# Values of the first attention projected token-major, four head blocks at a time; two buffers for the first output projection's weights

## The diff under test

The values are projected with tokens on partitions: the context tile is the stationary operand, and four blocks of value weights side by side (512 columns) are the moving one. One call `value_tile` makes the values of 128 tokens for four blocks in one PSUM bank, with six matmuls, and ACT copies the bank to vnat. Four value tiles are made in the start, four at the end of round 1, and the eight of the second four blocks at the end of round 5. vT, its transposes and the second copy are gone. Value weights come as two loads of 512 KB, the first ahead of x's tiles 4 to 7. The key projection of a round moves ahead of the seventh part of its query projection. The buffers for weight scans go from six to four. The weight blocks of the first output projection alternate between two buffers.

```diff
         ctxnat = at("ctxnat", OT + 16384, [P, BP, C], F32)
-        SCANS = 6
+        SCANS = 4
         wvnat = at("wvnat", OT + 24576, [P, NB, C], F32)
...
         vT = at("vT", SCR, [P, T], F32)
-        vnat = at("vnat", SCR + 4096, [P, BP, P], F32)
+        vnat = [at(f"vnat{i}", SCR + 2048 * i if i < 4 else WB + 12288 + 2048 * (i - 4), [P, 4 * P], F32)
+                for i in range(BP)]
         vself = at("vself", SCR + 4096, [P, BP, HD], F32)
...
         wnat = at("wnat", WB, [P, KD, P], F32)
+        wout_nat = [wnat, at("wout_odd", SCR + 16384, [P, KD, P], F32)]
         wt = [[wboth[:, u, part] for part in range(2)] for u in range(2)]
-        kvnat = at("kvnat", WB + 20480, [P, 2, C], F32)
-        kvt = [at("kvt_hi", WB + 22528, [P, 2, KC, P], F32R), at("kvt_lo", WB + 24576, [P, 2, KC, P], F32R)]
+        knat = at("knat", WB + 20480, [P, C], F32)
+        kwt = [at("kwt_hi", WB + 22528, [P, KC, P], F32R), at("kwt_lo", WB + 24576, [P, KC, P], F32R)]
+        vwt = [at(f"vwt{part}", OT + 57344 + 4096 * part, [P, KC, 4, P], F32R) for part in range(2)]
         ct = [at("ct_hi", CX, [P, KC, T], F32R), at("ct_lo", CX + 8192, [P, KC, T], F32R)]
...
-            def weight_group(g):
-                transpose_group([wnat[:, 4 * g + m, :] for m in range(4)])
-
-            def kv_weight_transposes(t):
-
-                pe.wait_ge(kvnat_in, t * 32 + 32)
-                for s in range(2):
-                    transpose_group([kvnat[:, s, m * P:(m + 1) * P] for m in range(KC)])
+            def weight_group(g, nat=wnat):
+                transpose_group([nat[:, 4 * g + m, :] for m in range(4)])
+
+            def key_weight_transposes(t):
+
+                pe.wait_ge(knat_in, t * 16 + 16)
+                transpose_group([knat[:, m * P:(m + 1) * P] for m in range(KC)])
+
+            def value_weights(group, k):
+                return [wvnat[:, 4 * group + m, k * P:(k + 1) * P] for m in range(4)]
+
+            def value_tile(i, s, n):
+
+                for k in range(KC):
+                    for cp, wp in ((0, 0), (0, 1), (1, 0)):
+                        last = nc.tensor.matmul(pj[s][n][:, :], ct[cp][:, k, i * P:(i + 1) * P], vwt[wp][:, k, :, :],
+                                                start=(k == 0 and cp == wp), stop=(k == KC - 1 and cp == 1))
+                last.then_inc(v_full, 1)
...
                     [ctxnat[:, 2 * g + tt, k * P:(k + 1) * P] for k in range(KC) for tt in range(2)])
-            kv_weight_transposes(0)
+            key_weight_transposes(0)
             keep_clock(8)
             wait_norm()
-            project(0, [k_[:, 1] for k_ in kvt], ct, range(KC), KC)
-            project(1, [k_[:, 0] for k_ in kvt], ct, range(KC), KC)
+            project(1, kwt, ct, range(KC), KC)
             weight_rows_scaled(0)
             tile_transposes(0, 3)
-            wait_groups(groups_made())
-            pe.wait_ge(v_ready, 1)
+            tiles = groups_made()
+            pe.wait_ge(wv_in[0], 16)
+            transpose_group(value_weights(0, 0))
+            spare_group(value_weights(0, 1))
+            value_made = groups_made()
+            wait_groups(tiles)
             project(0, wt[0], xt, range(2), KD, (0,))
+            wait_groups(value_made)
+            pe.wait_ge(k_ready, 1)
+            value_tile(0, 1, 0)
+            value_tile(1, 1, 1)
             tile_transposes(0, 4)
             project(0, wt[0], xt, (4, 5), KD, (0,))
+            value_tile(2, 0, 1)
             tile_transposes(0, 6)
             project(0, wt[0], xt, (7,), KD, (0,))
+            pe.wait_ge(v_ready, 1)
+            value_tile(3, 1, 0)
             wait_groups(tiles)
+            pe.wait_ge(v_ready, 3)
             project(0, wt[0], xt, range(4), KD, (1,))
             weight_group(0)
+            begun = groups_made()
             weight_group(1)
...
-                if attend:
-                    pe.wait_ge(k_ready, t)
-                else:
-                    wait_transposed()
-                    pe.wait_ge(k_ready, t)
+                wait_groups(begun)
+                pe.wait_ge(k_ready, t)
+                if not attend:
+                    pe.wait_ge(v_ready, 4)
+                elif t in (2, NB - 2):
+                    pe.wait_ge(v_ready, 6 if t == 2 else BP + 2)
+                whole = groups_made()
                 q = lambda k: project(u, wt[u], xt, (k,), KD)
                 q(0)
-                kv_weight_transposes(t)
+                key_weight_transposes(t)
+                keys_made = groups_made()
                 q(1)
...
                 q(3)
+                wait_groups(whole)
                 q(4)
                 q(5)
+                if t == 3:
+                    pe.wait_ge(wv_in[1], 16)
+                    for k in range(KC):
+                        transpose_group(value_weights(1, k))
+                pe.wait_ge(q_ready, t)
+                if t in (2, NB - 2):
+                    pe.wait_ge(v_ready, BP if t == 2 else 2 * BP)
+                wait_groups(keys_made)
+                project(1 - u, kwt, ct, range(KC), KC)
                 q(6)
                 next_weights(t)
+                made = groups_made()
                 q(7)
                 weight_group(1)
-                kv_products(t, u)
+                if t in (1, NB - 3):
+                    value_tiles(t, u)
+                return made
...
-            def kv_products(t, u):
-                pe.wait_ge(kv_hi, t * 2 + 2)
-                pe.wait_ge(v_ready, t)
-                keys, values = [[k_[:, s] for k_ in kvt] for s in range(2)]
-                project(1 - u, keys, ct, range(KC), KC)
-                pe.wait_ge(q_ready, t + 1)
-                project(u, values, ct, (0,), KC)
-                value_transposes(0)
-                project(u, values, ct, (1,), KC)
-                value_transposes(1)
-
-            cross_round(1, 1, False)
+            def value_tiles(t, u):
+
+                first, done = (4, 0) if t == 1 else (0, BP)
+                pe.wait_ge(k_ready, t + 1)
+                for i in range(first, BP):
+                    if i == first + 2:
+                        pe.wait_ge(q_ready, t + 1)
+                    if i >= first + 4:
+                        pe.wait_ge(v_ready, done + i - 1)
+                    value_tile(i, 1 - u if i < first + 2 else u, i % 2)
+
+            begun = cross_round(1, 1, False)
             for t in range(2, NB):
-                cross_round(t, t % 2, True)
+                begun = cross_round(t, t % 2, True)
...
+            def wait_out_block(b):
+                if b % 2:
+                    pe.wait_ge(wout_in, 16 * (b // 2 + 1))
+                else:
+                    pe.wait_ge(wnat_in, 16 * (NB + 1 + b // 2))
+
             def output_start(p):
                     if p == 0:
-                        pe.wait_ge(wnat_in, 16 * (NB + 1 + b))
-                        weight_group(0)
-                        weight_group(1)
+                        wait_out_block(b)
+                        weight_group(0, wout_nat[b % 2])
+                        weight_group(1, wout_nat[b % 2])
...
                 sp.dma_start(ctxnat[two * SQ:(two + 1) * SQ, :, :], ctx_pairs[two, 0:SQ]).then_inc(ctx_in, 16)
-            load_w(kvnat[:, 0, :], rows_of(wkv, 0), kvnat_in)
-            load_w(kvnat[:, 1, :], rows_of(wkv, NB), kvnat_in)
+            load_w(knat[:, :], rows_of(wkv, 0), knat_in)
             for i in range(2, 4):
             load_w(flat, rows_of(wq, 0), wnat_in)
+
+            def load_value_weights(group):
+                rows = wkv[(NB + 4 * group) * P:(NB + 4 * group + 4) * P, :]
+                load_w(wvnat[:, 4 * group:4 * group + 4, :], rows.rearrange("(t p) c -> p t c", p=P), wv_in[group])
+
+            load_value_weights(0)
             for i in range(4, TT):
-            load_w(wvnat[:, :, :], wkv[NB * P:2 * NB * P, :].rearrange("(t p) c -> p t c", p=P), wv_in)
+            load_value_weights(1)
...
                 load_w(flat, rows_of(wq, t), wnat_in)
-                sp.wait_ge(kv_hi, t * 2)
-                load_w(kvnat[:, 0, :], rows_of(wkv, t), kvnat_in)
-                load_w(kvnat[:, 1, :], rows_of(wkv, t + NB), kvnat_in)
+                sp.wait_ge(kw_hi, t)
+                load_w(knat[:, :], rows_of(wkv, t), knat_in)
                 for i in scans_in(t):
             def load_wout(t):
-                sp.wait_ge(w_hi, 2 * (NB + t))
-                load_w(flat, rows_of(wout, t), wnat_in)
+                if t == 0:
+                    sp.wait_ge(w_hi, 2 * NB)
+                elif t == 1:
+                    sp.wait_ge(w_scaled, NB)
+                else:
+                    sp.wait_ge(w_hi, 2 * (NB + t - 1))
+                load_w(wout_nat[t % 2][:, :, :].rearrange("p k n -> p (k n)"), rows_of(wout, t),
+                       wout_in if t % 2 else wnat_in)
...
-            def kv_weight_high():
-                for s in range(2):
-                    round_high(kvt[0][:, s, :, :], (KC, P), kv_hi)
```

(86 more changed lines are left out.)

## The program it belongs to

```python
def _L0_xattn_ref(q, latent_kv, Wq, Wkv_expand, Wout):
    B, S, H, NH, L = (2, 1024, 1024, 16, 256)
    HD = H // NH
    qp = q @ Wq.T
    kv = latent_kv @ Wkv_expand.T            # (tokens, 256) @ (256, 2048)
    k, v = jnp.split(kv, 2, axis=-1)
    ...                                      # 16 heads of 64
    scores = jnp.einsum('bhqd,bhkd->bhqk', qh, kh) * inv_sqrt_d
    causal = jnp.tril(jnp.ones((sq, sk), dtype=bool))
    scores = jnp.where(causal, scores, jnp.finfo(scores.dtype).min)
    attn = jax.nn.softmax(scores, axis=-1)
    out = jnp.einsum('bhqk,bhkd->bhqd', attn, vh)
    return out.transpose(0, 2, 1, 3).reshape(b, sq, H) @ Wout.T

x = x + _L0_xattn_ref(_layernorm(x, axis=-1), ctx_512, Wq, Wkv_expand, Wout)
x = x + _L0_attn_ref(_layernorm(x, axis=-1), ...)
x = x + _L0_ffn_ref(_layernorm(x, axis=-1), ...)
```

## Baseline

| | |
|---|---|
| median of 3 executions | 1002.06 us (1001.52 to 1002.14) |
| the profiled execution | 1001.27 us, its span 999.3 us |
| PE busy | 981.7 us, 98% of the span |
| DVE busy | 684.4 us, 68% |
| ACT busy | 525.8 us, 53% |
| POOL busy | 264.7 us, 26% |
| granted TensorE clock | 1.00 of full speed |
| PE busy in 25 to 50 us of the span | 19.93 of 25 us |
| PE busy in 50 to 75 us | 23.78 of 25 us |
| PE busy in 75 to 200 us | 124.30 of 125 us |
| PE busy in 200 to 250 us | 49.29 of 50 us |

### One profiled run, no edit

The page is one execution under the profiler, slowest core; times in us unless marked ns, Lnnn a source line. Parts: engine busy times, 40 slices in busy tenths (PEclk is TensorE's granted clock), DMA queues, the critical chain, the costliest instruction groups (busy, mean ns, idle before and its releaser), DMA issues.

```text
span 999.3 us, 20781 instructions
## 1 busy us (share of the span) xinstructions
PE 981.7 (98%) x8826; PEld 699.6 (70%) x8826; DVE 684.4 (68%) x1141; ACT 525.8 (53%) x912; POOL 264.7 (26%) x136
## 2 busy tenths in 40 slices
PE   8799999999999999999999999999999999999998
PEld 7456666688995555588985444444447999999997
DVE  6645455554375799968988999999977664655501
ACT  4687777431133455552237787787887443433410
POOL 2100000000028110101234556557565322222200
PEclk9999999999999999999999999999999999999999
DMA  9345341011210532323325234233336545546331
GB/s 284 138 135 191 118 139 53 22 44 58 65 47 26 156 105 77 85 75 107 106 99 229 96 137 137 98 124 124 108 107 199 181 135 193 180 141 212 135 116 43
DMA packets 67692, 120.63 MB, mean 121 GB/s; under 512 B 5840, under 2 KB 36560, under 8 KB 67472
## 3 DMA queue, kind: packets, MB, share of 16 engines
q1 hardware_dynamic: 67600, 119.30, 36.2%
HBM read 93.85 MB, written 25.17 MB: 119 GB/s over the span
## 4 chain that ended last, share of the span: by engine, by line
PE 88%; DVE 6%; issue 3%; ACT 1%; POOL 1%; DMA 0%; DVEq 0%; SPq 0%; POOLq 0%
PE pj L856 22%; PE pj L805 22%; PE pj L440 21%; PE pj L631 11%; PE tr L407 7%; PE sc L494 2%; PE sc L517 2%; DVE xs L1753 1%; PE sc L427 1%; DVE wb L1704 1%; DVE gsum L1701 1%; POOL xnat L349 1%; DVE stats L1759 1%; DMA xs<-in_x 0%; DVE expo L1716 0%
## 5 line engine op out<-in xcount | busy, mean ns | idle before, releaser
L856 PE MATMUL pj<-ternP,hsplit 128*128 128x256 bf16 x2048 | 228.1, 273 | 0.0
L372 POOL TENSOR_TENSOR wb<-wb,gscale 128x1024 bf16<-128x1024 bf16 x64 | 124.1, 1939 | 372.0 <-DVE wb L1706 372.0
L856 PEld LDWEIGHTS pj<-ternP,hsplit 128*128 128x128 f16 x2048 | 199.2, 98 | 22.6
L631 PE MATMUL pj<-owt,ot_hi 128*128 128x256 f16 x1024 | 169.8, 273 | 0.6 <-DVE xs L1753 0.6
L805 PE MATMUL pj<-xf_lo,ternP 128*128 128x512 f16 x512 | 154.9, 379 | 0.0
L805 PE MATMUL pj<-xf_hi,ternP 128*128 128x512 f16 x512 | 154.9, 379 | 0.0
L440 PE MATMUL pj<-xt_hi,wboth 128*128 128x512 f16 x512 | 146.8, 380 | 3.2 <-DVE xt_lo L1435 2.8
L631 PE MATMUL pj<-owt,ot_lo 128*128 128x256 f16 x512 | 139.6, 273 | 0.0
L1267 ACT ACTIVATE turned<-tr,up 128x128 bf16<-128x128 bf16 x256 | 69.3, 382 | 98.4 <-PE tr L407 98.4
L1701 DVE TENSOR_REDUCE gsum<-wb 128x16 f32<-128x1024 bf16 x64 | 77.6, 1213 | 48.5 <-ACT wb L1252 48.3
L631 PEld LDWEIGHTS pj<-owt,ot_hi 128*128 128x128 f16 x1024 | 99.2, 98 | 12.5 <-issue 0.6
(11 more groups left out here) (171 smaller groups left out, 1366.4 us busy)
## 6 DMA issues: line engine op xcount, KB each, us to landing
wf<-in_L_ffn_W_fc SPq DMA_DIRECT2D x32, 512.0 KB, 4.0
ternary_kept<-turned SPq DMA_DIRECT2D x64, 256.0 KB, 2.0
ternP<-ternary_kept SPq DMA_DIRECT2D x64, 256.0 KB, 2.9
wf<-in_L_ffn_W_proj SPq DMA_DIRECT2D x32, 512.0 KB, 4.8
scan<-in_L_attn_w_qkv SPq DMA_DIRECT2D x9, 512.0 KB, 5.6
xs<-in_x SPq DMA_DIRECT2D x8, 512.0 KB, 10.4
wnat<-in_L_xattn_Wq SPq DMA_DIRECT2D x8, 512.0 KB, 3.3
scan<-in_L_xattn_Wout SPq DMA_DIRECT2D x8, 512.0 KB, 6.3
```

Source lines behind the costliest of these rows:

```text
L372: nc.gpsimd.tensor_tensor(part, part, gscale[u][:, :].unsqueeze(2).to_broadcast([P, GR, GROUP]), ALU.mult).then_inc(tern_ready, 1)
L631: last = nc.tensor.matmul(part, ot[op][:, k, i * P:(i + 1) * P], owt[pair][:, :, wp, k, :], start=(k == 0 and op == wp and i % 2 == 0), st ...
L856: last = nc.tensor.matmul(pj[s][n][:, (i % 2) * WIDE:(i % 2 + 1) * WIDE], hsplit[:, blk, part, i * P:(i + 1) * P], ternP[c // 2 % 2][:, :, ...
```

## Expected

The prediction took TensorE to bound the rounds and every later stage. Its terms, -7.0 + 0 + 1.5 - 0.3, gave about -5.8 us and 996.2 us, 8 times in 10 between 992.5 and 1000.5 us.

## Timing with the edit

New time over old: 0.9932, so faster.

The kernel takes 995.2 us (median; 994.81 to 995.9) against 1002.1 us before in the same comparison, a ratio of 0.9932 with a 95% interval of 0.9915 to 0.9949: 6.9 us less. The profiled spans differ by 6.5 us (999.3 and 992.8); the two profiled executions took 1001.27 and 994.81 us, which differ by the same 6.5 us and lie at the low end of their kernels' executions.

The account below looks back on a forecast made before the run.

Parts of the forecast that it names:

- a sum of -5.8 us: Whole kernel: -7.0 for transposes, 0 for the move, +1.5 for new waits, -0.3 for the output weights' two buffers.
- TensorE bounds the rounds, so what leaves its list leaves the time: First attention's rounds and every later stage: TensorE is the bound, busy 124.30 of 125 us from 75 to 200 us.
- the work that left that engine: ScalarE loses 16 copies of vT and 16 of vnat and gains 16, net 9.6 us; not the bound.
- 64 transposes at eight in 0.87 us are 7.0 us: Transposes of vT on TensorE: eight take 0.87 us on the chain, so removing 64 is worth 7.0 us.
- 12 value matmuls move into the start, which gets 2.6 us longer, so the move cancels: Rounds to start: 12 value matmuls take 2.6 us off the rounds, and the start gets about 2.6 us longer.
- the delay by the value weights' low parts ahead of the statistics: Start: value weights' parts on ScalarE and VectorE stand ahead of tiles 4 and 5's statistics, delaying them about 1.3 us.
- the 5.59 us: Start: TensorE's supposed wait for the next normalised tile, 5.59 us, which can hide the first two value tiles.
- A round waits 0 to 0.4 us for weights that the one before turned last, in five rounds; with two scan buffers fewer, the load of the 25th weight scan comes late and holds round 6 up by 1 to 2 us: Rounds: turned weights handed straight on cost 0 to 0.4 us in five rounds; round 6's values product may wait 1 to 2 us.
- The two buffers give back under 0.5 us: First output projection: two buffers for the output weights give back under 0.5 us, entered in the sum as -0.3.
- The 1.5 us of new waits: Rounds: waits for turned weights and for the 25th scan's load, entered in the sum as +1.5 us.

## Afterwards

### Why the prediction was right, and where a step of it was off

The main cause is the 64 transposes on TensorE's list that turned the projected values (vT) back, and that the change leaves out. With 64 transposes put back on TensorE alone, and everything else of the change kept, the kernel took 1002.0 us, the time before the change (ratio 1.0002, 0.9993 to 1.0012); without them it takes 995.2 us. The forecast was 996.2 us from a sum of -5.8 us; measured were -6.9 us. The size of the transposes was right by its reasoning. That the rest of the sum came within 1.1 us is partly luck, as the last two steps below show.

- **"TensorE bounds the rounds, so what leaves its list leaves the time": right.** TensorE was busy 124.30 of the 125 us from 75 to 200 us. With ScalarE's 16 copies put back, its busy time was the old one (526.3 us) and the kernel took 995.14 us: the work that left that engine (9.6 us forecast, 8.0 us measured) was rightly left out of the sum.
- **"64 transposes at eight in 0.87 us are 7.0 us": right.** Put back, they cost 6.8 us. The group's mean of 272 ns per transpose would have said 17 us, and its busy time 9.4 us: both hold overlap. The chain's length of a run of eight is the size that counts.
- **"12 value matmuls move into the start, which gets 2.6 us longer, so the move cancels": right in size.** Round 1 began 2.79 us later (2.8 to 3.3 us in four profiles with this start), and the rounds lost 12 matmuls of 0.227 us, 2.7 us. They had been sized by a run of six query products, 1.29 us, where six value matmuls take 1.36 to 1.39 us. Of the reasons given, the delay by the value weights' low parts ahead of the statistics is borne out: the stretch of the chain between the second and third normalisation on GpSimd grew from 5.59 to 6.95 or 6.96 us in the three profiles without a lower clock there, 1.36 us (1.3 forecast). But the 5.59 us were read as a wait of TensorE, which was idle for only 3.90 us there. The third value tile stands in the chain with 1.39 us, and the fourth too, which the forecast had not counted; it replaces waits of 0.97 and 0.43 us that TensorE had before.
- **What the move into the start is worth was left open by the forecast.** With all four value tiles taken out of the start and made at the end of round 1, the kernel took 1000.01 us, and in its profile round 1 began only 0.24 us earlier: TensorE idled for 3.27 us and ran behind it partly at 1.2 GHz, which cost 1.67 us. Its executions ran from 998.61 us, where the mean granted clock was 1.00, to 1002.25 us, where it was 0.997. So having the tiles in the start is worth 3.4 to 3.7 us where the clock holds, and they also fill a hole behind which the clock can fall.
- **"A round waits 0 to 0.4 us for weights that the one before turned last, in five rounds; with two scan buffers fewer, the load of the 25th weight scan comes late and holds round 6 up by 1 to 2 us": missed.** Two values products in the middle of the rounds stand 17.78 us apart and no wait for weights is listed between them; round 6 has no wait for the scan either. The work leaving the rounds explains the 8.5 us that they gave back: 56 transposes are 6.1 us (the last eight stood in the output projection), 12 value matmuls 2.7 us, and six transposes of value weights that went to the start 0.7 us, 9.5 us in all; TensorE's idle time between the same two points grew by 1.1 us (2.40 to 3.53 us), which leaves 8.4. The forecast had those six transposes at nothing.
- **"The two buffers give back under 0.5 us": the step that failed.** It was read from the kernel before, where TensorE waited only 0.62 us at the end of round 7. But there the key and value products of round 7 stood between the first and the second block of output weights and hid the load. The change takes them away, and with one buffer and the old order of loads again the kernel took 998.11 us: a wait of 4.05 us for the DMA, and a lower clock behind it (mean 0.66). The second buffer is worth 2.9 us in the changed kernel. It doesn't remove an old wait, it prevents a new one, and what is left of it is 2.31 us of waiting for VectorE's low parts of the output weights, 1.7 us more than before.

The two misses lie on opposite sides. The 1.5 us of new waits was about the size of the wait that came (1.7 us), but it came at the output projection's start and not in the rounds. That the two came out alike is luck. The interval of the ratio (5.1 to 8.5 us) holds the forecast's 5.8 us as well as the 6.5 us of the spans.

### What to carry to other kernels

Where TensorE is the bound, size a removed run of small instructions by how long such a run stands in the chain of waits, not by the mean of one: eight transposes took 0.87 us, not 8 x 0.272. When work leaves the end of a stage, ask what it was hiding there: here it was the load of the next stage's second weight block, and the double buffer that looked worthless in the profile before was worth 2.9 us after. Work moved into a stage that waits for data can pay twice, by its own time and by filling a hole behind which TensorE's clock falls. And a kernel whose executions lie 3.6 us apart is read by its groups, with the granted clock of each beside it, and not by its median alone.

### What the runs showed of the hardware

- Two waits on TensorE, of 3.27 us with the start's value tiles moved out and of 4.05 us with one buffer for the output weights, were each followed by a stretch at the lower clock (mean 0.65 and 0.66), which cost 1.67 and 1.2 us. In the kernel before, waits of 1.78 and 1.72 us with six matmuls between them left the granted clock at 1.00.
- The drop isn't bound to one long wait. In the changed kernel the clock had a mean of 0.58 from 23 to 27 us, behind waits of 1.66 and 0.22 us, and with ScalarE's copies put back 0.57; in the three other profiles with the same code up to there it stayed at 1.00. The drop cost 0.3 to 0.4 us by way of VectorE, whose low parts waited for the slower transposes: the stretch between the second and third normalisation took 7.24 and 7.33 us with it and 6.95 or 6.96 us without. The start times alone hide this, as the work ahead of them did not end at the same time in all profiles: the third normalisation began at 31.39 us with the drop and at 31.62 us without, in the kernel with the transposes put back. The changed kernel's window and its chain, then the chain of the kernel with the transposes put back:

```profile
23.00:27.00 4.00, 4.00 (x21) 0.58 0.85 250
```

```profile
24.10 7.24 issue
```

```profile
24.61 6.96 issue
```

- The granted clock differs between executions of one kernel. With the start's value tiles moved out, four of nine had a mean of 1.00 and took 998.61 to 998.89 us, the five others 0.997 or 0.998 and took 1000.01 to 1002.25 us. What sets 1000 and 1002 us apart among these is not shown.
- A matmul of 512 columns took 0.227 us with the 4-byte type in which the context and value weights are held and 0.215 us in f16. The Trainium skill, in "TensorE: Matmul & The Clock Gate" under "Wait — 56ns, not 53.3ns?", has 215.7 ns for back-to-back matmuls of 512 columns at 2.4 GHz. The f16 ones agree, with six in 1.29 us. Why the 4-byte ones take 0.012 us more wasn't tested.
